# A Mamba2 scan rewritten in channel layout, its steps put in one interleaved order by hand

**Profile.** The page is one execution under the profiler, slowest core; times in us unless marked ns, Lnnn a source line. Parts: engine busy times, 40 slices in busy tenths (PEclk is TensorE's granted clock), DMA queues, the critical chain, the costliest instruction groups (busy, mean ns, idle before and its releaser), DMA issues. The chain is left out here.

```text
span 3471.0 us, 48919 instructions
## 1 busy us (share of the span) xinstructions
PE 3132.7 (90%) x15276; PEld 2451.1 (71%) x15276; DVE 1881.8 (54%) x3711; ACT 1487.5 (43%) x2664; POOL 882.1 (25%) x674
## 2 busy tenths in 40 slices
PE   7999999999697599999999999999999999999957
PEld 5777777777575467767777767777777777777645
DVE  3665555555443264555555555555556556556532
ACT  2444443343441254454454454454454454454421
POOL 1111111110000042342432332332332332333310
PEclk9999999999798599999999999999999999999966
DMA  3111001000210221111111111111111111111001
GB/s 113 40 33 33 27 27 33 24 30 7 70 60 26 85 67 41 41 52 46 44 51 44 41 51 49 39 48 56 39 48 56 35 45 56 42 38 50 26 27 40
DMA packets 102813, 154.52 MB, mean 45 GB/s; under 512 B 23600, under 2 KB 32672, under 8 KB 102368
## 3 DMA queue, kind: packets, MB, share of 16 engines
q1 hardware_dynamic: 102608, 151.89, 14.4%
HBM read 140.57 MB, written 11.27 MB: 44 GB/s over the span
## 5 line engine op out<-in xcount | busy, mean ns | idle before, releaser
L1607 POOL TENSOR_TENSOR scan_w_lo<-scan_w_raw,scan_w_hi 128x512 fp32r<-128x512 f32 x288 | 399.8, 1388 | 796.2 <-ACT scan_w_hi L1662 796.2
L87 PE MATMUL scan_ps_a<-all_xnT_hi,scan_w_hi 128*128 128x512 f32 x1152 | 497.6, 432 | 47.6 <-DVE scan_cv L1759 27.3
L1759 DVE SCALAR_TENSOR_TENSOR scan_cv<-scan_ps_a,scan_conv,scan_cv 128x511 f32<-128x511 f32 (+2 forms) x480 | 359.1, 748 | 190.1 <-ACT scan_cv L1690 178.8
L89 PE MATMUL scan_ps_a<-all_xnT_hi,scan_w_lo 128*128 128x512 f32 x1152 | 457.6, 397 | 0.0
L88 PE MATMUL scan_ps_a<-all_xnT_lo,scan_w_hi 128*128 128x512 f32 x1152 | 457.4, 397 | 0.0
L1947 PEld LDWEIGHTS scan_ps_y<-scan_xdt,scan_dec 128*128 128x128 f32 x2048 | 260.0, 208 | 95.7 <-DVE scan_tmp L1794 57.4
L1947 PE MATMUL scan_ps_y<-scan_xdt,scan_dec 128*128 128x64 f32 x2048 | 271.5, 295 | 49.5 <-DVE scan_tmp L1794 26.5
L87 PEld LDWEIGHTS scan_ps_a<-all_xnT_hi,scan_w_hi 128*128 128x128 f32 x1152 | 223.5, 194 | 110.7 <-issue 54.9
L1775 DVE TENSOR_TENSOR scan_dec<-scan_dec,scan_cb 128x512 f32<-128x512 f32 x256 | 184.3, 761 | 210.3 <-ACT scan_dec L1719 209.4
L519 ACT ACTIVATE attn_prob<-attn_prob,attn_row_min 128x128 f32<-128x128 f32 (+3 forms) x256 | 144.2, 563 | 260.5 <-DVE attn_row_min L617 257.3
L89 PEld LDWEIGHTS scan_ps_a<-all_xnT_hi,scan_w_lo 128*128 128x128 f32 x1152 | 220.8, 192 | 49.4
(11 more groups left out here) (242 smaller groups left out, 6873.7 us busy)
## 6 DMA issues: line engine op xcount, KB each, us to landing
scan_w_raw<-in_m_w_in SPq DMA_DIRECT2D x288, 256.0 KB, 2.6
scan_wo_raw<-in_m_w_out SPq DMA_DIRECT2D x64, 256.0 KB, 2.7
attn_wq_raw<-in_w_qk SPq DMA_DIRECT2D x40, 256.0 KB, 2.8
attn_wo_raw<-in_w_o SPq DMA_DIRECT2D x32, 256.0 KB, 2.9
all_acc<-in_w_gate_up SPq DMA_DIRECT2D x24, 256.0 KB, 2.7
val_scratch<-attn_prob SPq DMA_DIRECT2D x16, 256.0 KB, 2.3
attn_val<-val_scratch SPq DMA_DIRECT2D x16, 256.0 KB, 2.6
m_cs_l<-cs_scratch SPq DMA_DIRECT2D x192, 4.0 KB
```

Source lines behind the costliest of these rows:

```text
L87: pe.matmul(out, l_hi, r_hi, start=start, stop=False)
L89: return pe.matmul(out, l_lo, r_hi, start=False, stop=stop)
L1607: pool.tensor_tensor(w_lo[w % RING][:, :, :], w_raw[w % RAW][:, :, :], f32(w_hi[w % RING][:, :, :]), ALU.subtract).then_inc(w_lo_done, 1)
L1759: ins = dve.scalar_tensor_tensor(out=cv[n % 2][:, k:SEQ], in0=bank[:, 0:SEQ - k], scalar=conv_sb[:, n, CONV_K - 1 - k:CONV_K - k], in1=cv[ ...
```

**Starting point.**

| | before |
|---|---|
| median of 3 runs | 3481.3 us (3466.83 to 3482.98) |
| profiled execution: its time, its span | 3472.88 us, 3471.0 us |
| TensorE matmul busy (PE) | 3132.7 us, 90% |
| TensorE weight load busy (PEld) | 2451.1 us, 71% |
| VectorE, ScalarE, GpSimd busy | 54%, 43%, 25% |
| mean granted TensorE clock | 0.941 of full speed |

**Computes.**

```python
gate, xBC, dt = split(hidden @ in_proj_w.T)
x, B, C = split(silu(causal_conv4(xBC)))
dt = clip(softplus(dt + dt_bias)); dA = dt * A
cs = cumsum(dA within a chunk); xdt = x * dt
Ydiag = (C @ B.T * tril(exp(cs_l - cs_s))) @ xdt           # inside the chunk
states = B.T @ (exp(cs_last - cs) * xdt)                    # what the chunk adds
prev  = running sum: prev * exp(cs_last) + states
Yoff  = (C @ prev) * exp(cs)                                # from earlier chunks
y = (Ydiag + Yoff + x * D) * silu(gate)
out = (y * rsqrt(mean(y^2 over the group) + eps) * norm_w) @ out_proj_w.T
```

**Patch.** The scan's two functions are rewritten. y is kept in channel layout (channels on partitions), from the diagonal product on. The diagonal product loads `xdt` (64 columns) as weights and streams the 128 columns of `dec`, two heads side by side on the partitions; the product with the state loads the state, 8 tiles of 128 columns, and streams `c_ch`. The transposes of y are gone. The squares are added over the 8 tiles by GpSimd, and one one-column matmul per chunk sums over the partitions. `exp(cs)` is computed once in the phase before, stored, and loaded broadcast by DMA for three chunks of each unit. `x * D` is made by ScalarE in channel layout. Three shared PSUM banks serve the chunk products. The order of each engine is written out, a list of its own per engine, and repeated per unit. The main parts (a line of "..." stands for what is left out):

```diff
-        ps_t = p.ps("t")
-        ps_y = [p.ps(f"y{i}") for i in range(2)]
+        ps_r = [p.ps(f"r{i}") for i in range(3)]
...
# TensorE
-                        elif step == "turn_y":
...
-                                for t in range(GT // 2):
-                                    col = (h * GT // 2 + t) * P
-                                    mm = pe.transpose(bank[:, t * P:(t + 1) * P], y_of(n)[:, col:col + P],
-                                                      g.ident[:, :])
...
-                                    mm = pe.matmul(bank[:, k * MP:(k + 1) * MP], dec[:, hh, :],
-                                                   xdt[:, hh * MP:(hh + 1) * MP], start=True, stop=True)
+                            mm = pe.matmul(bank[k % 2 * MP:(k % 2 + 1) * MP, k // 2 * P:(k // 2 + 1) * P],
+                                           xdt[:, c, hh * MP:(hh + 1) * MP], dec[:, hh, :], start=True, stop=True)
...
-                                    pe.matmul(free_y(cc, "off", h)[:, :], c_ch[:, rows],
-                                              state[:, h * 512:(h + 1) * 512], start=True, stop=True)\
+                        for t in range(GT // 2):
+                            at = (h * GT // 2 + t) * P
+                            mm = pe.matmul(bank[:, t * P:(t + 1) * P], state[:, at:at + P], c_ch[:, rows],
+                                           start=True, stop=True)
...
-                            for t in range(GT):
-                                mm = pe.matmul(ps_l[0][:, 0:1], yg[:, t, :], ones[:, :], start=t == 0,
-                                               stop=t == GT - 1)
+                        pe.matmul(bank[:, 0:1], ssum[:, :], ones[:, :], start=True, stop=True)\
+                          .then_inc(ssq_done, 1)
...
+                    gate_took(b, 2); proj(b, 14, ps_a[0]); cbm_took(b, 1); y_diag(b, 2, ps_r[2])
+                    st_took(b, 0); y_diag(b, 3, ps_r[0]); st_took(b, 1); cb_product(b, 2, ps_r[1])
+                    exp_took(b, 6); logs(b, 8, ps_l[0]); exp_took(b, 7); logs(b, 9, ps_l[1])
+                    y_took(b, 2); y_off(b, 2, ps_r[2]); y_took(b, 3); y_off(b, 3, ps_r[0])
+                    exp_took(b, 8); logs(b, 10, ps_l[0]); exp_took(b, 9); logs(b, 11, ps_l[1])
+                    cbm_took(b, 2); new_state(b, 2, ps_r[1]); yoff_took(b, 2); new_state(b, 3, ps_r[2])
+                    gate_took(b, 3); proj(b, 15, ps_a[1]); gate_took(b, 4); proj(b, 16, ps_a[0])
...
+                    gate_took(b, 6); proj(b + 1, 0, ps_a[0]); acc_took(b, 0); proj_out(b, 1, ps_out)
+                    gate_took(b, 7); proj(b + 1, 1, ps_a[1]); y_took(b, 7); sum_squares(b, 1, ps_r[0])
+                    conv_took(b + 1, 0); proj(b + 1, 2, ps_a[0]); yoff_took(b, 6); turn(b + 1, 0, ps_r[1])
+                    conv_took(b + 1, 1); proj(b + 1, 3, ps_a[1]); acc_took(b, 1); proj_out(b, 2, ps_out)
...
# GpSimd
+                    def x_decayed(u, n):
...
+                        pool.tensor_tensor(heads(xdt[:, n, :]), heads(xdt[:, n, :]), param(1, u, n), ALU.mult)\
+                            .then_inc(xdd_done, 1)
+                    def add_off(u, n):
...
+                        pool.tensor_tensor(y_of(n)[:, :, :], y_of(n)[:, :, :], ecs[:, :, :], ALU.add)\
+                            .then_inc(yadd_done, 1)
+                    def add_squares(u, n):
+                        flat = y_of(n)[:, :, :].rearrange("p t n -> p (t n)")
+                        pool.tensor_tensor(flat[:, 0:512], flat[:, 0:512], flat[:, 512:1024], ALU.add)\
+                            .then_inc(ssum_step, 1)
+                        pool.tensor_tensor(flat[:, 0:256], flat[:, 0:256], flat[:, 256:512], ALU.add)\
+                            .then_inc(ssum_step, 1)
+                        pool.tensor_tensor(ssum[:, :], flat[:, 0:128], flat[:, 128:256], ALU.add)\
+                            .then_inc(ssum_done, 1)
...
# SyncE
+                        for f in range(2):
+                            sp.dma_start(ecs[f * MP:(f + 1) * MP, :, :],
+                                         m.ecs_dram[group, u % BATCH * QT + n, f].broadcast_to([MP, GT, CHUNK]))\
+                              .then_inc(ecs_loaded, 16)
```

More of the change, by code:

```diff
@@ L1133 @@
 SEL_ROWS = 64 + 3 * GHM
+NPAR_K = 3
 BIG = 1e30
@@ L1197, in _ @@
                     sp.dma_start(dst[:, :], src).then_inc(loaded, 16)
-                sp.wait_ge(exp_done, 6)
+                sp.wait_ge(ecs_done, 2)
+                for h in range(2 * MG):
+                    at = h // 2 * GHM + h % 2
+                    sp.dma_start(m.ecs_dram[h // 2, :, h % 2].rearrange("c t l -> t c l"),
+                                 ecs[at:h // 2 * GHM + GHM:2, :, :]).then_inc(stored, 16)
+                sp.wait_ge(exp_done, 4)
                 sp.wait_ge(dt_a_done, 2)
@@ L1217, in _ @@
                 act.activation(e[:, :, :], e[:, :, :], ACT.Ln, bias=1.0).then_inc(soft, 1)
-                for a in range(3):
+                for i in range(2):
+                    act.wait_ge(own, 3 + i)
+                    act.activation(ecs[:, i * HALF:(i + 1) * HALF, :],
+                                   ps_cs[i][:, :].rearrange("p (c n) -> p c n", c=HALF), ACT.Exp)\
+                       .then_inc(ecs_done, 1)
+                for a in range(2):
                     for i in range(2):
                         act.wait_ge(exp_mm, 2 * a + i + 1)
-                        act.activation(by_group(a + 1, i), grouped(ps_exp[(2 * a + i) % 4][:, :]
+                        act.activation(by_group(a + 1, i), grouped(ps_exp[2 * a + i][:, :]
                                        .rearrange("p (c n) -> p c n", c=HALF)), ACT.Exp).then_inc(exp_done, 1)
@@ L1229, in _ @@
                    .then_inc(w_lo_done, 1)
-                for n in range(2):
-                    dve.tensor_copy(m.cs_r[n][:, :], sel_r[:, :])
-                    dve.tensor_copy(m.cs_l[n][:, :], sel_l[:, :])
+                dve.tensor_copy(m.cs_r[:, :], sel_r[:, :])
+                dve.tensor_copy(m.cs_l[:, :], sel_l[:, :])
                 dve.tensor_copy(m.mask[:, :], mask[:, :])
@@ L1284, in _, with mamba_groups_phase @@
                         mm.then_inc(cs_mm, 1)
-                for a, lhs in enumerate((tri, after_tri, ones)):
+                for a, lhs in enumerate((after_tri, ones)):
                     for i in range(2):
[L1287 to L1290, removed]
+                        pe.matmul(ps_exp[2 * a + i][:, :], lhs[:, :],
                                   dt_a[:, i * HALF:(i + 1) * HALF, :].rearrange("p c n -> p (c n)"),
                                   start=True, stop=True).then_inc(exp_mm, 1)
-def mamba_groups_phase(nc, g, m, w_in, conv, d_skip, norm_w, w_out):
+def mamba_groups_phase(nc, g, m, w_in, conv, d_chan, norm_w, w_out):
     with ExitStack() as st:
@@ L1353, in mamba_groups_phase @@
         par_loaded = s("par_loaded")
-        cs_loaded = [s(f"cs_loaded{i}") for i in range(2)]
+        cs_loaded = s("cs_loaded")
+        ecs_loaded = s("ecs_loaded")
         in_done = s("in_done")
@@ L1359, in mamba_groups_phase @@
         silu_done = s("silu_done")
+        xg_done = s("xg_done")
         gate_done = s("gate_done")
         turn_done = s("turn_done")
-        tok_done = s("tok_done")
+        btok_done = s("btok_done")
+        xdt_done = s("xdt_done")
+        cb_done = s("cb_done")
+        cbm_done = s("cbm_done")
         l_done = s("l_done")
         l_exp = s("l_exp")
-        cb_done = s("cb_done")
-        cb_copied = s("cb_copied")
         m_done = s("m_done")
-        xdt_done = s("xdt_done")
-        skip_done = s("skip_done")
+        ydiag_done = s("ydiag_done")
+        yoff_done = s("yoff_done")
+        st_done = s("st_done")
+        y_taken = s("y_taken")
+        yoff_taken = s("yoff_taken")
+        st_taken = s("st_taken")
         xdd_done = s("xdd_done")
         scaled = s("scaled")
[L1372 to L1377, removed]
+        yadd_done = s("yadd_done")
         yg_done = s("yg_done")
+        hi_done = s("hi_done")
+        lo_done = s("lo_done")
         sq_done = s("sq_done")
-        yg_hi_done = s("yg_hi_done")
-        yg_lo_done = s("yg_lo_done")
+        ssum_step = s("ssum_step")
+        ssum_done = s("ssum_done")
         ssq_done = s("ssq_done")
@@ L1386, in mamba_groups_phase @@
         acc_done = s("acc_done")
-        NIN = BATCH * NW
+        LEAD = 32
         NCV = GT + 2
         NTK = GT + 1
-        NC = TT
         NQ = GHM // 4
-        NPAR = 3
+        NL = QT * NQ
+        NST = QT - 1
+        NPAR_LOADS = 3
         CS_LOADS = 4
[L1395 to L1484, removed]
-            for k, kind in enumerate(("off", "diag", "st")):
-                if (kind == "off" and cc % QT == 0) or (kind == "st" and cc % QT == QT - 1):
-                    continue
-                for h in range(2):
-                    bank = h
-                    y_slots[cc, kind, h] = (bank, y_last.get(bank, 0), count)
-                    count += 1
```

(191 more changed lines are left out.)

760 lines of the change are left out of this document (358 added, 402 removed).

**Estimate beforehand.** TensorE was taken to bound the scan: 2.4 us less in each of 64 chunks, 154 us, gives 3327 us; some 40 us of idle time won back gives 3287 us. Predicted 3290 us, between 3190 and 3420.

**After the run.** Faster: a run takes 9.4% less time than it did.

| | before | after |
|---|---|---|
| median | 3478.4 us (4 runs) | 3150.2 us (4 runs, 3142.6 to 3151.4) |
| ratio | | 0.9056, 95% interval 0.9029 to 0.9084 |
| TensorE busy | 3132.7 us | 2822.9 us |
| GpSimd busy | 882.1 us | 1112.3 us |

The change makes the kernel 328 us faster. The forecast was 3290 us, and its range ended at 3190: the direction was right, the gain 1.7 times what was forecast.

The account below looks back on a forecast made before the run.

Parts of the forecast that it names:

- squares summed on GpSimd, one matmul left: TensorE's stream, each of 64 chunks: 16 instructions in 1.84 us become one matmul of about 0.23 us, 1.61 us less.
- no transposes of y: TensorE's stream, each of 64 chunks: the transposes of y go, 0.79 us less.
- diagonal product, operands swapped: TensorE's diagonal product in each chunk: swapping its operands should cost the same, with no gain counted.
- idle time won back, and the rest: TensorE's idle time, about 118 us over the scan: the written order takes away a third, some 40 us.
- what bounds the scan: Scan: TensorE sets the pace, busy 377.67 of 400 us; what leaves its stream leaves the time if others feed it.
- The forecast's sum of 2.4 us per chunk: TensorE's stream in the scan: total taken out of each of 64 chunks, 154 us in all, giving 3327 us.
- its own 0.12 us for the state product: TensorE's state product in each chunk: goes from 1.88 us to 16 instructions of 0.11 us, 1.76 us.
- the step from one float32 matmul to another: Diagonal product: 0.118 us per 64-column instruction, 0.11 us per 128-column one, so swapped operands gain nothing.
- the way to the slower side: Strict engine lists, three shared banks: some 13 products per unit wait 1 us more, adding 208 us; slower, chance 0.11.

Follow-up runs that it names:

- difference of three runs: Changed kernel with non-alternating diagonal product, squares on TensorE and eight transposes per chunk: 3306.9 us, 157 us more; the first two edits alone cost 41 and 82 us.

**Why the prediction was right about the direction and too small.**

**The cause.** TensorE set the pace of the scan before and after, and the change shortens its stream. With the sum of squares and the transposes of y put back, and the diagonal product at its old price (128 columns of weights in place of 64), all under the new order, the kernel took 3361.6 us in place of 3150.2: 211 of the 328 us are the shorter stream. The other 117 us stay with the order and the rest of the rewriting. The split holds under the new order; what the shorter stream would have given under the old one, no run shows.

| part of the gain | forecast | measured |
|---|---|---|
| squares summed on GpSimd, one matmul left | 103 us | 82 us (put back alone: 3231.9 us) |
| no transposes of y | 51 us | 34 us (difference of three runs) |
| diagonal product, operands swapped | 0 | 86 us (put back alone, with wide weights: 3235.8 us) |
| idle time won back, and the rest | 40 us | 117 us (what the three together leave) |

The first three measured singly make 202 us, together 211 us, so they add up about.

**Right: what bounds the scan.** The forecast said that what comes off TensorE's stream comes off the time as long as it is fed. With 91 us of busy time put back by the eight one-column matmuls, 82 us came back. The squares and the transposes were priced about rightly in the stream (1.55 us per chunk from start to start for the squares, where the forecast took 1.61 from busy times) and are worth somewhat less in time, because a little of what is added falls into TensorE's idle time. The forecast's sum of 2.4 us per chunk leaves out its own 0.12 us for the state product, some 8 us in all; from start to start that product gained 0.03 us.

**Wrong: the step from one float32 matmul to another.** This is the step that failed. The forecast took 0.118 us for an instruction of the diagonal product with 64 streamed columns (a busy time; from start to start it was 0.112) and 0.11 us for one with 128, concluded that swapping the operands gains nothing, and put the term at zero; it measured 86 us. That the two were equal though one streams twice the columns should have given the reason away: both load 128 columns of weights, and so does the one-column matmul, at 0.106 us. The width of the weights set the price, not the stream. The swap loads 64 columns. In the stream an instruction then takes 0.059 us, 2048 of them 109 us less than before. Two runs split it. With the halves of the partitions written one after the other it took 0.078 us and the kernel 3191.5 us: 41 us are due to the alternation. That two instructions on different halves then overlap is the likely reading; the rows show only the shorter distance. With the weights widened to two heads an instruction took 0.112 us and the kernel 3235.8 us: 44 us more are due to the narrow weights, whose load took 137 ns on average in place of 192.

Two pages of the Trainium skill bear on this. "TensorEngine Tiling (Array Packing)", section "Performance Considerations", names the very step, a swap of the stationary and the streamed operand with two column tiles where the streamed dimension is 64, and its section "Overview" gives up to twofold for such a dimension; this trace agrees, 0.112 to 0.059 us, a factor of 1.9. "TensorE: Matmul & The Clock Gate", section "LDWEIGHTS (loading the stationary operand)", says that a load takes time by its columns, whatever the rows; the run with wide weights agrees on the columns, 0.112 us against 0.078 us for 128 and 64 of them; all these loads have 128 rows, so no run here shows the rest.

**Too small: the idle time and the rest.** The forecast took a third of 118 us of idle time, 40 us, for the order. In the changed kernel TensorE's idle time in the body of the scan fell only from 111 to 96 us, so that this term came out at 15 us there. With the old products under the new order it fell by 37 us, from 111 to 74: the order does cover waits about as forecast, but less of them when the stream is shorter. What the forecast left out is the clock. The mean granted clock of the body rose from 0.97 in the kernel before to 0.99 with the old products under the new order; with two levels, 2.4 and 1.2 GHz, these means stand for about 122 and 38 us at the lower one, and as work takes about twice as long there, some 42 us come back (an estimate, good to some 20 us, since the means are rounded). Together that is about 79 of the 117 us; the other 38 us were not tested, nor was any single part of the 117.

**That the written order is the whole gain** is ruled out, since the old products under it give back 211 us. But the gain does depend on the order: with five gate tiles (projection tiles of the gate) of each unit, one group of one sequence, moved from between the chunk products to a place behind them the kernel took 3331.1 us, 181 us more, with 120 us more idle time and a clock of 0.95 in place of 0.98. The waits that the forecast named as the way to the slower side, products held up one behind the other, are there; in the written order the tiles cover them. But 73 us of the waits in that run are the output projection's, which then came right behind the gate tiles that it needs. The kernel before had tiles between its chunks too, so these 181 us are the price of this one other order, not what the change gained by its own.

**What to carry to other kernels.**

When matmuls with 1, 64 and 128 streamed columns cost the same in a trace, look to the weights for the price: make the narrower operand the weights, and let neighbours write different halves of the partitions. When TensorE is full, price the change by the distance from start to start in its stream, and expect a part of it to be lost in idle time (here up to 14% of the busy time put back). Count idle time twice in part: where 120 us more were not covered, the granted clock fell from 0.98 to 0.95 and the same work was busy 51 us longer.

**What the runs showed of the hardware that was not expected.**

From start to start, float32 instructions with 128 columns of weights took 0.106 us with 1 streamed column, 0.112 us with 64 and 0.112 us with 128, but 0.45 us with 512 (the state product before, 1.81 us by 4); with 64 columns of weights and 128 streamed 0.078 us, and 0.059 us when neighbours alternate between the halves of the partitions.

VectorE's product of `dec` with the C-B matrix (128x512, both operands in SBUF) took 763 ns on average before and 1286 ns after the change, with the same shape. The trace places the added time: in the whole scan of the changed kernel the 82 products with no GpSimd operation beside them took 676 to 694 ns, as such ones did before (675 to 694 ns), and the 174 with one beside them 1566 ns on average. Two products in a row without and with GpSimd's work beside them, and a part of that work:

```profile
1816.40 1.29 DVE L1783 TENSOR_TENSOR scan_dec<-scan_dec,scan_cbm 128x512 f32<-128x512 f32 x2 [2.00 <-ACT scan_dec L1685]
1826.79 4.15 DVE L1783 TENSOR_TENSOR scan_dec<-scan_dec,scan_cbm 128x512 f32<-128x512 f32 x2
1827.55 2.85 POOL L1560 TENSOR_TENSOR scan_y<-scan_y,scan_ecs 128x1024 f32<-128x1024 f32 x1
```

Taking GpSimd's adds of the squares away left the mean at 1210 ns, since its other operations still lie beside most of the products; no run took those away. What this cost is not shown: VectorE does not set the pace, but TensorE's longest wait after the change, 41.1 us, is for VectorE.

The clock behind an idle stretch, in the timeline of PE after the change and in the windows view:

```profile
1910.38 0.49 PE L87 MATMUL scan_ps_a<-all_xnT_hi,scan_w_hi 128*128 128x512 f32 x1 [1.94 <-issue]
1910.70 0.39 PE L88 MATMUL scan_ps_a<-all_xnT_lo,scan_w_hi 128*128 128x512 f32 x1
1910.93 0.40 PE L89 MATMUL scan_ps_a<-all_xnT_hi,scan_w_lo 128*128 128x512 f32 x1
...
1911.45 0.63 PE L88 MATMUL scan_ps_a<-all_xnT_lo,scan_w_hi 128*128 128x512 f32 x1
1911.88 0.63 PE L89 MATMUL scan_ps_a<-all_xnT_hi,scan_w_lo 128*128 128x512 f32 x1
...
1911.40:1914.00 2.60, 2.60 (x7) 1.98 (x6) 0.28 (x1) 0.96 (x2) 0.00 (x0) 0.50 0.02 6
```

Behind 1.94 us of idle time the first matmuls still stand 0.23 us apart; from 1911.45 on the same ones stand 0.43 us apart, at a granted clock of 0.50 (1.2 GHz). The clock fell about a microsecond after work had begun again.
